# Two layers of attention and sorted experts on one core: the sorted groups of layer 0 move three stages behind the states, and their results get a second buffer

## The edit

Group k's own stage is no longer stage k but stage k+3 (`LAG = 3`): stages 0 to 2 have no group, then follow ten with one, thirteen in all. The list of stages is written as a loop. `g_y` has two buffers, and the bias addition of a group waits for the scatters of the group two before it.

```diff
-        g_y = view(4 * C).rearrange("p (j c) -> p j c", j=4)
+        g_y = [view(4 * C).rearrange("p (j c) -> p j c", j=4) for _ in range(2)]
...
         def before(grp):
-            return (grp[0] - 1, grp[1]) if grp[0] else None
+            return (grp[0] - 1, grp[1]) if grp and grp[0] else None
...
             v.wait_ge(g_yp, batch(grp) + 1)
             alone(v)
-            last = (grp[0] - 1, grp[1])
-            if grp[0] >= 1:
-                v.wait_ge(g_sc[1 - r], (uses(last) + 1) * 64)
+            if grp[0] >= 2:
+                v.wait_ge(g_sc[r], uses(grp) * 64)
                 alone(v)
-            v.tensor_tensor(g_y, psum[:, 3, :].rearrange("p (j c) -> p j c", j=4), g_w[r][:, :, 1, :],
+            v.tensor_tensor(g_y[r], psum[:, 3, :].rearrange("p (j c) -> p j c", j=4), g_w[r][:, :, 1, :],
                             ALU.add).then_inc(g_yr, 1)
...
-                    ap=g_id[r][:, j:j + 1], axis=0), in_=g_y[:, j, :], in_offset=None,
+                    ap=g_id[r][:, j:j + 1], axis=0), in_=g_y[r][:, j, :], in_offset=None,
...
-            group_numbers(v, grp)
+            if grp:
+                group_numbers(v, grp)
...
+        LAG = 3
+
         def states(eng, stage):
-            stage(eng, None, None, (0, 0), (0, 0))
-            stage(eng, None, (0, 0), (1, 0), (1, 0))
-            for i in range(B // 2 - 1):
-                stage(eng, (0, i), (1, i), (2, i), (2, i))
-                stage(eng, (1, i), (2, i), (3, i), (3, i))
-            stage(eng, (B - 2, 0), (B - 1, 0), None, (B, 0))
-            stage(eng, (B - 1, 0), None, None, (B + 1, 0))
+
+            def one_of(n, count):
+                return (n, 0) if 0 <= n < count else None
+
+            for k in range(NGR + LAG):
+                stage(eng, one_of(k - 2, B), one_of(k - 1, B), one_of(k, B), one_of(k - LAG, NGR))
```

More of the change, by code:

```diff
@@ L943, in state_pe @@
             if three:
-                group_pe_transposes(pe, grp)
+                if grp:
+                    group_pe_transposes(pe, grp)
                 b = batch(three)
@@ L963, in state_pe @@
                 mm.then_inc(b_g, 1)
-            if not three:
+            if grp and not three:
                 group_pe_transposes(pe, grp)
@@ L981, in state_act @@
                 act.activation(a_oT, psum[:, 6, :], ACT.Copy).then_inc(b_oTs, 1)
-                group_act(act, grp)
+                if grp:
+                    group_act(act, grp)
             if three:
```

## What the kernel has to compute

```
xn = layernorm(x)
x  = x + L0_attn(xn) + L0_ffn(xn)

L0_attn: q = xn + xn@Wq + bq;  k, v likewise with two weight sets each
         k = silu(k)+0.5, divided by its norm for each head (q likewise)
         state = product over both sets of  k^T v        (per batch and head, 8x8)
         out   = q @ state;  out = layernorm(out)*ln_g + ln_b;  out @ Wo + bo
L0_ffn:  expert = argmax of softmax(xn @ router);  y = xn @ expert_w[expert] + expert_b[expert]
         out = y * weight of that expert                 (8 experts, top 1)
```

## Baseline

| | |
|---|---|
| median of 3 runs | 721.59 us (721.18 to 723.63) |
| the profiled execution | 724.73 us, its span 723.0 us |
| granted clock of TensorE, mean | 0.848 of full speed |
| busy share: PE, DVE, ACT, POOL | 73%, 55%, 40%, 35% |
| stages of `states` and the last group | from 97 to 211 us of the span |

### One profiled run, no edit

One profiled execution on the slowest core, in us unless ns is written; L12 is line 12 of the kernel. 1 busy time (PEld: TensorE's weight loads), 2 busy tenths in 40 slices (PEclk: granted clock), 3 DMA queues, 4 the chain that ended last, 5 costly groups with the idle time before them and its releaser, 6 DMA issues.

```text
span 723.0 us, 20905 instructions
## 1 busy us (share of the span) xinstructions
PE 526.4 (73%) x7216; PEld 420.3 (58%) x7217; DVE 400.0 (55%) x1082; ACT 291.1 (40%) x746; POOL 253.6 (35%) x303
## 2 busy tenths in 40 slices
PE   5939926778505836887888787787589999999840
PEld 3926625666402814555575475565488888888740
DVE  6477835776229575977879788787211111111117
ACT  1305722444300113436444454352055555555534
POOL 6064570665664000535234330000024343434430
PEclk8558956999956556899999999998689999999975
DMA  9998113333313300101011010000144444444539
GB/s 237 216 239 135 37 48 112 114 114 109 103 41 101 104 1 1 47 26 43 20 34 32 24 33 3 3 3 3 44 158 163 153 166 157 160 162 155 176 104 283
DMA packets 80939, 69.84 MB, mean 97 GB/s; under 512 B 8452, under 2 KB 66499, under 8 KB 80862
## 3 DMA queue, kind: packets, MB, share of 16 engines
q1 hardware_dynamic: 71696, 55.00, 27.7%
q0 software_dynamic: 6624, 12.70, 5.4%
q10 hardware_dynamic: 2542, 1.08, 0.6%
HBM read 22.66 MB, written 23.22 MB: 63 GB/s over the span
## 4 chain that ended last, share of the span: by engine, by line
PE 27%; DVE 19%; SPq 15%; issue 13%; DMA 9%; ACT 7%; POOL 7%; ACTq 1%; DVEq 0%; POOLq 0%
SPq L1109 5%; SPq L1122 4%; DMA ydram<-arena,g_id 4%; SPq L1132 3%; POOL ydram L831 3%; PE psum L558 3%; ACT arena L1518 3%; DVE arena L1649 3%; PE psum L1381 2%; ACT arena L1510 2%; PE psum L1151 2%; DMA arena<-arena 2%; PE psum L1436 2%; POOL sorted L690 2%; DVE arena L1629 2%
## 5 line engine op out<-in xcount | busy, mean ns | idle before, releaser
L690 POOL DMA_INDIRECT sorted<-xr_all,slot x96 | 95.6, 996 | 159.8 <-DVE arena L1629 121.0
L1221 POOL DMA_INDIRECT ydram<-arena,f_id x71 | 69.7, 982 | 200.2 <-DVE f_id L1197 188.0
L1182 ACT ACTIVATE arena<-psum,b1T 128x128 f32<-128x128 f32 x284 | 81.2, 368 | 78.2 <-PE psum L1151 71.7
L1205 DVE TENSOR_TENSOR arena<-psum,b_bc 128x128 f32<-128x128 f32 x71 | 20.7, 292 | 142.0 <-PE psum L1162 142.0
L1151 PE MATMUL psum<-arena 128*128 128x128 f32 x568 | 82.5, 290 | 14.1 <-DMA arena<-arena 11.2
L1151 PEld LDWEIGHTS psum<-arena 128*128 128x128 f32 x568 | 71.2, 197 | 26.6 <-issue 16.2
L1162 PE MATMUL psum<-w,arena 128*128 x568 | 80.5, 285 | 0.1
L1162 PEld LDWEIGHTS psum<-w,arena 128*128 128x128 f32 x568 | 68.8, 191 | 4.9 <-issue 1.3
L831 POOL DMA_INDIRECT ydram<-arena,g_id x40 | 43.0, 1075 | 48.6 <-DVE arena L820 22.8
L1546 ACT ACTIVATE arena<-arena 128x512 f32<-128x512 f32 x32 | 20.2, 630 | 71.9 <-DVE arena L1629 71.9
L1404 PE MATMUL psum<-arena 128*128 128x128 f32 (+3 forms) x64 | 23.4, 471 | 23.7 <-DVE arena L1666 16.8
(11 more groups left out here) (284 smaller groups left out, 1141.5 us busy)
## 6 DMA issues: line engine op xcount, KB each, us to landing
arena<-arena SPq DMA_DIRECT2D x71, 256.0 KB, 2.4
arena<-ydram SPq DMA_DIRECT2D x24, 256.0 KB, 4.2
arena<-mix SPq DMA_DIRECT2D x40, 128.0 KB
sorted<-pre_row SPq DMA_DIRECT2D x1, 4680.0 KB, 30.8
arena<-sorted SPq DMA_DIRECT2D x71, 65.0 KB, 1.9
sorted<-pre_row SPq DMA_DIRECT2D x1, 2600.0 KB, 22.1
arena<-sorted SPq DMA_DIRECT2D x10, 260.0 KB, 3.1
x_all<-in_L_attn_x_dram SPq DMA_DIRECT2D x8, 256.0 KB, 6.3
```

What stands on the lines that cost most here:

```text
L690: g.indirect_dma_start(out=dst, out_offset=bass.IndirectOffsetOnAxis(ap=slot[:, choice, t:t + 1], axis=0), in_=xr_all[:, t, :], in_offset= ...
L1182: ins = act.activation(f_hT[rr % 4][:, j * P:(j + 1) * P], psum[:, 2 + rr % 2, j * P:(j + 1) * P], ACT.Relu, bias=b1T[:, bass.ds(e * FC + ...
L1221: g.indirect_dma_start(out=ydram, out_offset=bass.IndirectOffsetOnAxis(ap=f_id[rr][:, :], axis=0), in_=f_y[rr], in_offset=None, bounds_che ...
```

## Expected

Bound: one g_y makes VectorE and GpSimd wait for each other, plus a head stall. Head to 111.9, stages to 159.7, last landing 201.0 instead of 210.97: gain 10.0 us, 721.59 to 711.6; range 709.0 to 716.0.

## Measured

The edit saved 0.98% of the run time.

The changed kernel takes 716.69 us (median of 20 runs, 713.81 to 723.73), the kernel before 723.67 us in as many runs beside it (719.84 to 734.79). The ratio is 0.9902, 95% interval 0.988 to 0.9925: about 7.1 us faster by the ratio, 7.0 by the two medians. Forecast were 10.0 us less and 711.6 us, with a range to 716.0. The direction is right, the gain is 2.9 us smaller than forecast, and the time lies 0.7 us above the range.

What follows compares the result with a forecast made beforehand.

Steps and rivals of the forecast that it cites:

- Reading of the bound: Stretch of the states: with one g_y VectorE and GpSimd wait for each other each 8.93 us period; head stall about 9.6.
- Head, 111.9: Stages 0 to 2 lose the group: L920 of stage 1 starts at 103.97, the next L1004 at 111.9 us.
- the row's own mixture: Head: TensorE's high and low clock levels taken as in the old trace, giving 111.9; all high about 111.5.
- The bound of 2 us more: Head: if the 16 products of L960 in stage 1 came to the low clock level, 2 us more, 113.9.
- Full stage, 8.04: Stages 3 to 7, without the landing wait, take 8.04 us each; without a cover up to 0.4 more.
- The cost of L1061 beside L820: GpSimd's L1061 now runs during VectorE's L820 in full stages: cost taken as 0, at most 2 us over four stages.
- The second buffer's landing "there 7 us early": Full stages: L820 needs only the landing of the group two before, which is there 7 us early.
- The rest of the groups: Groups 4 to 9 after 159.7: group 5's scatters start at 174.4, 5.13 us a group, last landing at 201.0.
- rival 1: A stage stays longer than 8.04 because thin covers fail: gain 5.5 to 8.5, about 714.6; chance 0.23.
- its four covers: Rival 1's thin margins: before L1017 and L1004, head's low clock (2.0), L820 waiting for L1061 (2), loads at the end (1).
- SyncE: End of the groups: its loads, 5.68 us a group, keep up with the scatters; fits by 0.5 us.
- Rival 3: Groups left at the end still take 7.74 us each: end at 212.4, 1.5 us slower, 723.1; chance 0.06.

Runs made afterwards that it cites:

- e1: Changed kernel with one result buffer again, so the lag of three stages alone; ratio 1.0142 to the kernel before.
- e9: The changed kernel run again unchanged, as a control on another chip; ratio 0.9896 to the kernel before.
- e4: Changed kernel with a lag of 2 stages instead of 3, two result buffers; ratio 0.9813 to the kernel before.
- e7: Changed kernel with lag 2 and four buffers for the row numbers instead of two; ratio 0.9879 to the kernel before.
- e8: e7 with the unused TensorE products of e6; ratio 0.9899 to the kernel before.
- e11: e7 with GpSimd issuing the group's scatters before the last addition in the last stage that has a batch; ratio 0.9799 to the kernel before.
- e10: Changed kernel with TensorE's gaps filled: 22 unused products ahead of the states, 1, 1, 3 and 2 in stages 0 to 2; ratio 0.9879 to before.
- e5: Changed kernel with 16 unused TensorE products ahead of the states; ratio 0.9902 to the kernel before.
- e6: e5 with 8 more unused products at the end of stage 8 and 4 in stage 9; ratio 0.9994 to the kernel before.
- e12: e7 with TensorE's gaps filled by unused products as in e10; ratio 0.9812 to the kernel before, 711.76 us.
- e2: Changed kernel with a lag of 0, so the second result buffer alone; ratio 0.9825 to the kernel before.

## Looking back

### Why the prediction missed, by its own steps

**Reading of the bound: right.** One buffer made a ring of L820, scatters and landing, and a stall at the head. Both waits are gone from the list after, and e1 brings the first back with its 9.0 us stages.

**Head, 111.9: the step that failed.** From the start of the copy it allowed 8.4 us to stage 2; the after trace has 9.67, e9 10.0. The chain was right, its clock was not. I took "the row's own mixture" of levels as if it were a property of the work. The runs show that it is not: the same work took 8.4 us at a granted clock of 0.80 (e1, e4), 9.7 to 10.1 at 0.55 to 0.57 (after, e9, e7, e8, e11), and 7.4 with the gaps filled, at 1.00. To stage 3 the forecast had 16.0 us; e1 has 16.0, after 17.2, e9 19.0 and e10 15.0. The bound of 2 us more stood in the text for stage 1; that stage 2 could be slow as well, 9.0 us in e9 instead of 7.6, did not.

That e1 meets the 8.4 is in part luck, since its mixture is another one than the row's. In the row the products L920 and L924 of stage 1 took 0.63 and 1.23 us, L940 and L960 1.66 and 1.95. In e1 the first two took 0.44 and 0.71, the other two 2.04 and 2.53.

**Full stage, 8.04: right**, 8.01 to 8.07. The cost of L1061 beside L820, put at 0 of a possible 2 us, is 0: L819 keeps its 0.69 us under L1063 in the rows above. VectorE was held up in another instruction: L810, a copy from SBUF to SBUF, takes 0.35 and in stage 3 0.95 us, not 0.16, and ends with L1063. That fell ahead of the 0.4 us of cover that was left. The Trainium skill, "SBUF — State Buffer", section "Who interferes with whom", has the copy able to enter the two-port mode and be shut out until GpSimd is done, and the addition with one SBUF input not: the trace agrees with both. In e7, where a copy L810 started 0.10 us ahead of the addition (117.75 and 117.85), it kept its 0.17 us.

**The second buffer's landing "there 7 us early": incomplete.** True of L820, but L810, which I had listed behind it, waits for a landing that is only just there (0.19 and 0.28 us of waiting in the after trace, 0.41 in e9) or late (1.12 to 1.39 us in e5, e6 and e10, 1.46 in e4).

**The rest of the groups: the same step failed again.** Pitch and landing were right (5.14 for 5.13, 2.17 for 2.18). The start of the tail was put 14.7 us into stage 8, and it was 15.9. Stage 9 starts 7.6 us behind stage 8, not 7.3, because L820 runs 0.4 us later than counted. The addition L1061 comes 7.05 us into it: I took the 6.0 of the earlier trace rows, a stage in which L951 still ran at the high level. Whether it does differs between executions: in e9, the same kernel, it did, and the addition came at 6.0. The scatters then follow it 0.15 us sooner than counted.

1.3 at the head and 1.2 here are the 2.4 us that are missing in the stretch, less 0.1 in the stages. By its gain this is rival 1, 5.5 to 8.5, which had 0.23. Of its four covers only one came true, the head's clock, at up to 2 us; the stages from 3 on kept to 8.04. In e9 the whole excess over the forecast stretch, 3.1 us, lies ahead of stage 3.

**SyncE: right**, not a bound. **Rival 3 (the lag costs): refuted as stated, true in substance.** The groups behind the states ran 5.1 us apart, so the change is faster. But three stages of lag are one too many for the stretch (e4, e7, e12). In the sum I priced the lag's benefit and its cost together, and never the two halves of the change apart: the same arithmetic gave 97 us for the second buffer alone once it was tried, in the expectation of e2, after the result.

**The range.** It was laid around 721.59, and a median of three runs is not that certain: 20 runs gave 723.67, and the part behind the change varied by 9 us between traces.

### What to carry to other kernels

If a change has two parts, price each alone: here the second buffer alone made the stretch as short as both together or shorter (97.4 us against 99.9), and the lag alone made the kernel slower. Delaying a side stream removes a stall at the front and lengthens the queue at the back; the right lag is the smallest at which its data are there when the main stream wants them (2, not 3, by the stretch; the times do not separate them). A duration read from one row holds for the clock that was granted there. Look at the granted clock of the rows from which a term is taken, and put both levels into the range; one trace cannot tell which of them the next execution gets, as after and e9 show.

### What was unexpected of the hardware

Unused products were of no use to L960 of batch 0 when TensorE stood idle again before it. 16 of them that ended 4.0 us ahead left it at 3.81 us (e5), 16 that ended 2.3 us ahead at 3.58 (e6), and 22 that ended 1.0 us ahead brought it to 2.05 (e10, e12). Their number differs too, so the gap alone is not shown to be what counts.

And a scatter that GpSimd starts while VectorE runs L1031, two inputs in SBUF, is held until VectorE is through. It takes 1.60 us instead of 0.98 and ends 0.85 us after L1031 does (138.43 and 139.28 in e4; 128.20 and 129.04 by the earlier trace rows and its timeline). The length depends on the start and the end does not: over the traces scatters that start 0.1 to 1.0 us into L1031 take 1.97 to 1.04 us and end 0.84 to 0.86 us after it. One that starts 0.1 us before L1031 takes its 0.98, and L1031 keeps its 1.22 to 1.23 us in all these cases.
